# Edge messages from a per-node table in place of an outer product per edge

### What does this kernel compute?

```python
# layer 0; pair_indices = [src, dst]
edge_mats = (bond_features @ kernel + bias).reshape(e, d, d)     # e = 100000, d = 32
neighbors = atom_features[pair_indices[:, 1]]
transformed = jnp.einsum('eij,ej->ei', edge_mats, neighbors)
l0 = jax.ops.segment_sum(transformed, pair_indices[:, 0], num_segments=n_atoms)
x = _layernorm(x + l0)
# layer 1, untouched
feat = jnp.concatenate([x[src], edge_attr], axis=1)
m = relu(feat @ W1.T + b1)                                       # mean over dst, then W2, b2
x = _layernorm(x + relu(mean @ W2.T + b2))
```

### What was edited?

Preparation multiplies every node's features by the edge kernel and by the bias: 17 rows of 32 values for each node (one row for each bond feature and one for the bias), 25 TensorE steps of 128 nodes, each copied by ScalarE and stored to `edge_table` in DRAM, 3200 x 17 x 32 x 4 bytes. In the message stage a piece of 250 edges loads 384 consecutive rows of that table (22 nodes and a part of one), three rows to a partition. For each of three chunks of 128 rows TensorE spreads the bond features (and a one for the bias) to the rows, VectorE compares the edge's node with the row's node and multiplies by the spread bond in one instruction, and TensorE turns the product with the loaded rows as weights. The near branch is replaced by this one, called close; the far branch stays and does not run with these inputs.

```diff
+PIECE = 2 * EDGE_TILE            # 250 edges
+PIECES = SUPER // PIECE          # 4
+CLOSE_CHUNKS = 3
+CLOSE_ROWS = CLOSE_CHUNKS * 128
...
 # preparation
             @block.gpsimd
+                nc.gpsimd.memset(x_cols_sb[:, :], 0.0).then_inc(cols_cleared, 1)
...
+            @block.tensor
+            def _(pe):
+                pe.wait_ge(kernel_loaded, 32)
+                for h in range(NODE_TILES):
+                    if h >= EDGE_PS:
+                        pe.wait_ge(edge_copied, h - EDGE_PS + 1)
+                    for part in range(2):
+                        here = slice(part * ROW * D // 2, (part + 1) * ROW * D // 2)
+                        last = nc.tensor.matmul(edge_ps[:, h % EDGE_PS, part, 0:ROW * D // 2], x_cols_sb[:, h * NODE_TILE:(h + 1) * NODE_TILE],
+                                                node_kernel_sb[:, here], start=True, stop=True)
+                    last.then_inc(edge_made, 1)
...
             @block.scalar
+                for h in range(NODE_TILES):
+                    act.wait_ge(edge_made, h + 1)
+                    nc.scalar.activation(edge_rows[:, h, :].rearrange("p (a r) -> p a r", a=2), edge_ps[:, h % EDGE_PS, :, 0:ROW * D // 2],
+                                         ACT.Copy).then_inc(edge_copied, 1)
+                    if (h + 1) % STORE_TILES == 0:
+                        tiles = slice(h + 1 - STORE_TILES, h + 1)
+                        act.wait_ge(edge_copied, h + 1)
+                        act.dma_start(edge_table.rearrange("(h p r) d -> p h (r d)", p=NODE_TILE, r=ROW)[:, tiles, :], edge_rows[:, tiles, :]).then_inc(edge_stored, 16)
...
 # message_stage, the branch that runs
+        def sync_close(sp):
+            def body(s, slot):
...
+                if later:
+                    sp.wait_ge(product_done, s * CLOSE_CHUNKS - CLOSE_CHUNKS)
+                    sp.sem_inc(slot_free, 1)
+                sp.dma_start(index[:, slot, :], row_table[ROWS_DST_NEAR:ROWS_DST_NEAR + 1, bass.ds(start, SUPER)].partition_broadcast(128)).then_inc(index_loaded[slot], 16)
+                if later:
+                    store_bonds(sp, s, slot, before)
+                elif first_use(s):
+                    sp.wait_ge(bond_cleared, 2)
+                load_bonds(sp, slot, start)
+                if later:
+                    sp.wait_ge(turned_done, s * CLOSE_CHUNKS - CLOSE_CHUNKS)
+                    sp.sem_inc(slot_free, 1)
+                for w in range(PIECES):
+                    sp.dma_start(table_rows[:, slot, w, :, :], edge_table[bass.ds(first_rows[w], CLOSE_ROWS), :].rearrange("(p c) d -> p c d", c=CLOSE_CHUNKS)
+                                 ).then_inc(table_loaded[slot], 16)
...
+        def vector_close(dve):
+            def body(s, slot):
+                dve.wait_ge(index_loaded[slot], times(s, slot) * 16)
+                for c in range(CLOSE_CHUNKS):
+                    dve.wait_ge(spread_done, s * CLOSE_CHUNKS + c + 1)
+                    if not (isinstance(s, int) and s < 2):
+                        dve.wait_ge(turned_done, s * CLOSE_CHUNKS - 2 * CLOSE_CHUNKS + c + 1)
+                    by_group = lambda a: a.rearrange("p (k e) -> p k e", e=GROUP)
+                    nc.vector.scalar_tensor_tensor(out=by_group(product[:, slot, c, :]), in0=by_group(index[:, slot, :]), scalar=close_node[:, c:c + 1],
+                                                   in1=spread_ps[:, SUPER_GROUPS * c:SUPER_GROUPS * (c + 1), 0:GROUP],
+                                                   op0=ALU.is_equal, op1=ALU.mult).then_inc(product_done, 1)
...
+        def scalar_close(act):
+            def high(s, slot):
+                act.wait_ge(bond_loaded[slot], times(s, slot) * 16 * SPLIT)
+                if not (isinstance(s, int) and s < 2):
+                    act.wait_ge(spread_done, s * CLOSE_CHUNKS - CLOSE_CHUNKS)
+                    act.wait_ge(bond_stored[slot], times(s, slot) * 16 - 16)
+                nc.scalar.activation(bond[:, slot, :], bond_whole[:, slot, :], ACT.Copy).then_inc(bond_high, 1)
+
+            def copy_turned(s, slot):
+                act.wait_ge(turned_done, s * CLOSE_CHUNKS + CLOSE_CHUNKS)
+                nc.scalar.activation(turned[:, slot, :, :], turned_ps[:, 0:SUPER_GROUPS * EDGE_TILE].rearrange("p (j e) -> p j e", e=EDGE_TILE),
+                                     ACT.Copy).then_inc(turned_copied, 1)
+
+            def copy_sent(s):
+                act.wait_ge(send_done, s + 1)
...
+            def body(s, slot):
+                high(s, slot)
+                if not first_use(s):
+                    if not (isinstance(s, int) and s < 2):
+                        copy_sent(s - 2)
+                    copy_turned(s - 1, 1 - slot)
...
+        def tensor_close(pe):
+            def spread(s, slot, c):
+                for k in range(SUPER_GROUPS):
+                    last = nc.tensor.matmul(spread_ps[:, SUPER_GROUPS * c + k, 0:GROUP], spread_close_sb[:, c, :], bond[:, slot, k * GROUP:(k + 1) * GROUP],
+                                            start=True, stop=True)
+                last.then_inc(spread_done, 1)
+
+            def turn(s, slot, c):
+                for w in range(PIECES):
+                    last = nc.tensor.matmul(turned_ps[w * D:(w + 1) * D, 0:PIECE], table_rows[:, slot, w, c, :], product[:, slot, c, w * PIECE:(w + 1) * PIECE],
+                                            start=c == 0, stop=c == CLOSE_CHUNKS - 1, skip_group_check=True)
+                last.then_inc(turned_done, 1)
+
+            def send(s, slot):
+                pe.wait_ge(turned_copied, s + 1)
+                wait(pe, send_copied, s)
+                for j in range(2):
+                    last = nc.tensor.transpose(send_ps[:, j * 128:(j + 1) * 128], turned[:, slot, j, :], identity_sb[:, :])
+                last.then_inc(send_done, 1)
+
+            def body(s, slot):
+                pe.wait_ge(bond_split, s + 1)
+                for c in range(CLOSE_CHUNKS):
+                    if not first_use(s):
+                        pe.wait_ge(product_done, s * CLOSE_CHUNKS - CLOSE_CHUNKS + c + 1)
+                    spread(s, slot, c)
+                    if not first_use(s):
+                        if c == 0:
+                            pe.wait_ge(table_loaded[1 - slot], times(s - 1, 1 - slot) * 16 * PIECES)
+                            wait(pe, turned_copied, s - 1)
+                        turn(s - 1, 1 - slot, c)
+                    if c == 1 and not (isinstance(s, int) and s < 2):
+                        send(s - 2, slot)
...
+        def pool_close(pool):
+            def body(s, slot):
+                pool.wait_ge(bond_high, s + 1)
+                bond_low(slot)
```

More of the change, by code:

```diff
@@ L244, in _ @@
             @block.scalar
             def _(act):
[L246 to L271, removed]
@@ L275, in _ @@
+                act.wait_ge(nodes_loaded, 32)
                 for half in range(HALVES):
@@ L277, in _ @@
                     nc.scalar.activation(high_part, whole, ACT.Copy).then_inc(pairs_high, 1)
[L278 to L282, removed]
+                act.wait_ge(edge_stored, 16 * (NODE_TILES // STORE_TILES))
             @block.vector
@@ L318, in _ @@
                                             op0=ALU.mult, op1=ALU.add))
-                for g in range(PER):
-                    at = slice(g * GROUP, (g + 1) * GROUP)
-                    step(v.tensor_scalar(near_16[:, at], rows_f[:, 0, at], low[:, g:g + 1], None, ALU.subtract))
+                for p in range(PREP_PIECES):
+                    at = slice(p * PIECE, (p + 1) * PIECE)
+                    step(v.tensor_scalar(near_16[:, at], rows_f[:, 0, at], piece_low[:, p:p + 1], None, ALU.subtract))
                 v.sem_inc(rows_ready, 1)
@@ L405, in message_stage @@
         bias_done = sem(name("bias_done"))
-        bond_whole = sb(ctx, name("bond_whole"), [128, 2, SUPER], F32)
-        raw = sb(ctx, name("raw"), [128, SUPER], F32)
-        bond_stored = [sem(name(f"bond_stored{i}")) for i in range(2)]
-        features_used = x_spread
         SUPER_TILES = SUPER_GROUPS * GROUP_TILES
@@ L443, in body @@
-                sp.sem_inc(slot_free, 1)
-                sp.dma_start(index[:, slot, :], row_table[row:row + 1, bass.ds(start, SUPER)].partition_broadcast(128)).then_inc(index_loaded[slot], 16)
-                def load_bonds():
-                    if first_use(s):
-                        sp.wait_ge(bond_cleared, 1)
-                    elif not (isinstance(s, int) and s < 2):
-                        store_bonds(s, slot, before)
-                    sp.sem_inc(slot_free, 1)
-                    for at in BONDS_AT[:SPLIT]:
-                        sp.dma_start(bond_whole[at:at + BOND, slot, :], bond_rows[:, bass.ds(start, SUPER)]).then_inc(bond_loaded[slot], 16)
@@ new lines, in body @@
+                sp.sem_inc(slot_free, 1)
+                load_bonds(sp, slot, start)
+                wait(sp, gather_ready, s * SUPER_GROUPS - SUPER_GROUPS)
```

(115 more changed lines are left out.)

276 lines of the change are left out of this document (125 added, 151 removed).

### What does the profiler show before the change?

How to read it: one execution, slowest core, us unless ns; L and a number is a source line. 1 busy time by engine, 2 the same in 40 slices (tenths; PEclk the granted TensorE clock), 3 DMA queues, 4 the chain that set the end, 5 groups by cost and what they waited for, 6 DMA issues and landing times. The chain is left out here.

```text
span 2100.6 us, 45182 instructions
## 1 busy us (share of the span) xinstructions
PE 1872.5 (89%) x12850; PEld 1396.4 (66%) x12851; DVE 1731.8 (82%) x1916; ACT 1290.6 (61%) x1865; POOL 838.8 (40%) x537
## 2 busy tenths in 40 slices
PE   0899999999998999999999986999999999997554
PEld 0455555555556999999999984666666666665554
DVE  4799999999998999999999965777777777765995
ACT  1444444444446999999999953666666666655441
POOL 0344333333330000000000007888888888885551
PEclk9999999999998999999999988999999999999555
DMA  5333333333330000000000004444444444441000
GB/s 156 114 110 110 110 110 110 111 111 110 111 110 7 1 0 0 0 0 0 0 0 0 0 1 107 93 94 93 95 98 94 97 93 94 94 93 39 0 0 9
DMA packets 116965, 135.35 MB, mean 64 GB/s; under 512 B 43663, under 2 KB 101527, under 8 KB 116934
## 3 DMA queue, kind: packets, MB, share of 16 engines
q1 hardware_dynamic: 96400, 123.40, 21.7%
q0 software_dynamic: 19200, 10.07, 3.4%
q10 hardware_dynamic: 1334, 1.51, 0.2%
HBM read 115.82 MB, written 18.63 MB: 64 GB/s over the span
## 5 line engine op out<-in xcount | busy, mean ns | idle before, releaser
L883 PE MATMUL src_sums_ps<-src_place,src_masked 125*128 125x400 f32 x3200 | 582.6, 344 | 5.7 <-DVE src_place L844 5.7
L883 PEld LDWEIGHTS src_sums_ps<-src_place,src_masked 125*128 125x128 f32 x3200 | 582.2, 188 | 6.5 <-DVE src_masked L837 6.4
L1150 DVE TENSOR_SCALAR pick_m<-index_m,node_id 128x1000 fp32r<-128x1000 int16 x550 | 428.0, 830 | 183.1 <-PE gather_ps_m L1283 170.9
L1129 POOL DMA_INDIRECT node_rows_m<-hidden_table,src_id_m x400 | 527.4, 1319 | 121.8 <-issue 116.0
L501 DVE TENSOR_TENSOR outer_m<-bond_ps_m,x_sb_m 128x1000 f32<-128x1000 f32 x400 | 470.5, 1197 | 55.8 <-PE turned_ps_m L600 46.5
L1283 PE MATMUL gather_ps_m<-pick_m,pair_parts 128*128 128x500 f32 x1300 | 392.1, 417 | 9.7 <-DVE pick_m L1150 9.7
L687 POOL TENSOR_TENSOR bond_m<-bond_whole_m,bond_m 64x1000 fp32r<-64x1000 f32 x100 | 233.2, 2332 | 350.4 <-ACT bond_m L548 350.4
L805 ACT ACTIVATE src_place<-node_iota,src_quarter_col 125x800 fp32r<-125x800 int16 x300 | 287.8, 960 | 54.3 <-PE src_sums_ps L883 54.1
L844 DVE TENSOR_SCALAR src_place<-node_iota,src_quarter_col 125x800 fp32r<-125x800 int16 x500 | 299.0, 632 | 10.5 <-PE src_sums_ps L883 3.3
L1283 PEld LDWEIGHTS gather_ps_m<-pick_m,pair_parts 128*128 128x128 f32 x1300 | 225.4, 192 | 97.3 <-issue 44.3
L644 PE MATMUL bond_ps_m<-bond_m,spread_bond_sb 128*128 128x500 f32 x800 | 274.3, 424 | 2.6 <-POOL bond_m L687 2.4
(11 more groups left out here) (135 smaller groups left out, 1770.3 us busy)
## 6 DMA issues: line engine op xcount, KB each, us to landing
index_m<-row_table SPq DMA_DIRECT2D x150, 250.0 KB, 3.3
gathered_m<-window_table SPq DMA_DIRECT2D x200, 64.0 KB, 1.8
bond_whole_m<-bond_rows SPq DMA_DIRECT2D x200, 62.5 KB, 2.4
bond_parts_dram<-bond_m SPq DMA_DIRECT2D x100, 125.0 KB, 3.1
bond_m<-bond_parts_dram SPq DMA_DIRECT2D x100, 125.0 KB, 2.4
bond_m<-bond_parts_dram SPq DMA_DIRECT2D x200, 62.5 KB, 2.6
mask_m<-half_table SPq DMA_DIRECT2D x100, 125.0 KB, 2.9
node_rows_m<-hidden_table,src_id_m POOLq DMA_INDIRECT x400
```

The source lines that it names most:

```text
L883: last = nc.tensor.matmul(sums_ps[:, a, b, 0:HALF_QUARTER], masked[:, slot, t, 2 * a:2 * a + 2, :].rearrange("p q c -> p (q c)"), place[:, ...
L1129: pool.indirect_dma_start(node_rows[:, slot, t, :], None, hidden_table, bass.IndirectOffsetOnAxis(src_id[:, at:at + 1], 0)).then_inc(rows_ ...
L1150: nc.vector.tensor_scalar(pick[:, pick_slot(h), :], index[:, slot, :], node_id[:, h:h + 1], None, ALU.is_equal).then_inc(pick_ready, 1)
```

### What were the times without the change?

| | |
|---|---|
| median of 3 runs | 2101.85 us (2100.23 to 2102.14) |
| profiled execution | 2102.42 us, span 2100.6 us |
| mean granted TensorE clock | 0.947 |
| TensorE busy | 1872.5 us (89% of the span) |
| VectorE busy | 1731.8 us (82%) |
| ScalarE busy | 1290.6 us (61%) |
| GpSimd busy | 838.8 us (40%) |

### Faster or slower?

Slower: a run takes 21.7% more time than it did.

The changed kernel takes 2557.08 us (2555.82 to 2558.68) against 2101.04 us (2099.82 to 2102.14) on the same chip: 1.217 times as long, 95% interval 1.215 to 1.219. The profiled execution has a span of 2556.3 us and a mean granted clock of 0.822.

The account below looks back on a forecast made before the run. The prediction took a serial loop of TensorE, ScalarE and GpSimd to bound the message stage: 100 x (8.8 - 5.8) = +300 us, plus about 10 us of preparation, gave 2410 us, range 2240 to 2500.

Parts of the forecast that it names:

- The busy times would shrink: Message stage, per 1000 edges: VectorE swaps one-hot and four 1.20 us products for about 3.6 us; TensorE loses work too.
- TensorE, ScalarE and GpSimd run one after the other: Message stage: spreads and turns, copy 0.38, rounding 1.03, subtract 2.33 us in series, some 0.25 between: 7.2 to 7.9 us.
- TensorE's three pairs of spread and turn take at most 3.96 us, with overlap nearer 3.3: TensorE's part of a message round: 3 x (0.72 + 0.60) = 3.96 us at most, nearer 3.3 with overlap.
- full clock throughout: Message stage with TensorE's granted clock never halved: the low end of the range, 2240 us.
- the half-clock figure of 5.5 us: TensorE's part of a message round: its 3.3 us become about 5.5 at half clock, and a round 9.5.
- Half clock in most rounds, 8.8 us on average: Message stage: TensorE at granted clock 0.50 in most rounds, about 8.8 us against 5.8 a round, +300 us.
- Preparation about 10 us longer: Preparation: building and storing a table of 7 MB adds an estimated 10 us.
- The strongest way to a faster end: Message stage: waits close no loop, engines overlap, TensorE's 4.0 us a round sets about 1930 us; chance of faster 0.04.

Follow-up runs that it names:

- the fastest version: Changed kernel with ScalarE's and SyncE's orders moved, one address read, preparation reordered, bond transfers on ScalarE's queue behind the rounding: 1945.97 us, ratio 0.926.

### Why was the prediction wrong: right loop, TensorE's part too small?

The prediction was slower, 2410 us with a range of 2240 to 2500; measured were 2557.08 us, 456 us above the kernel before where the forecast had 309.

**Main cause of the measured outcome.** ScalarE copies one round's turned result before it rounds the next round's bonds; the copy waits for the last matmul of TensorE's round, and TensorE's next round waits for GpSimd's subtract of those rounded bonds. So 6.15 us of TensorE and about 4.1 us of copy, rounding and subtract follow one another, 10.26 us for 1000 edges where the engines overlapped in 5.80 before. The pause also costs TensorE its clock: it runs 5 of its 6 us at 1.2 GHz in every round. The runs show it. With SyncE's queue relieved the changed kernel takes 2551 us, and with ScalarE's rounding moved ahead of those copies as well 2042 us. Moving only that rounding behind the copies in the old kernel took it from 2103 to 2480 us. Filling the pause with matmuls of zeros, with SyncE's queue relieved, held TensorE at 2.4 GHz and took 2334 us: the clock is 217 us of the loss.

Point by point:

- *The busy times would shrink.* Right. VectorE has three instructions of 1.26 us a round (1.20 was forecast), TensorE at full clock 3.92 us. With the waits opened, preparation reordered and the three bond transfers on ScalarE's queue the same arithmetic takes 1946 us, 7.4% below the kernel before.
- *TensorE, ScalarE and GpSimd run one after the other.* Right, by the waits (GpSimd 620 us for ScalarE from 150 to 950 us, TensorE 315 us for GpSimd). Copy 0.38 and rounding 1.03 us came as read from the old trace, the subtract as 2.29 where 2.33 was read.
- *TensorE's three pairs of spread and turn take at most 3.96 us, with overlap nearer 3.3.* This step failed. At full clock the part measures 3.92 us. The three pairs take 3.68 us of it, so overlap takes off 0.28 us and not 0.66; and two transposes, which the sum left out without a reason, add 0.24. A round at full clock measured 7.9 us, the top of the 7.2 to 7.9 that were forecast. That 3.92 lies so near the 3.96 of the full rows is luck, for the two nearly cancel. Both the low end of 2240 us for "full clock throughout" (measured 2334) and the half-clock figure of 5.5 us were built on the 3.3. The ratio of 5.5 to 3.3 stood on no row when it was forecast; the runs bear it out, with 1.20 us for a pair of spreads at half clock and 0.72 at full.
- *Half clock in most rounds, 8.8 us on average.* Half clock was right, its share too small. The granted clock is 0.50 in the first 5 us of TensorE's part and 1.00 only in the last one, round after round, and 0.67 in the mean of the stage. The Trainium skill, in "TensorE: Matmul & The Clock Gate" under "HAM oscillation", tells of a loop whose waits, for transfers there, throttle the clock anew in every pass; the trace agrees, with 0.50 at the start of each round, and here the wait is for GpSimd's subtract. Beside a pause of 4 us, 8.8 us left 4.8 for TensorE's part, and it took 6.15. By an estimate, the forecast's own mix of clocks makes 3.92 x 4.8/3.3 = 5.7 us of the full part, so about 0.9 us of the 1.35 too little come from its length and the rest from the clock's share. The stage as a whole grew by 432 us where 300 were forecast: 132 of the miss of 147.
- *Preparation about 10 us longer.* It was 22.6 us, which makes 13 more of the miss. No row stood behind the 10. Building the table alone keeps TensorE busy from 8.0 to 53.7 us, 1.83 us for each of 25 tiles, and ScalarE's other work, with the stores and loads that wait for it, comes only behind that; the forecast named the stored bytes and not this. Doing ScalarE's other work between the tiles brought the start of the stage forward by 2 us.
- *Not seen at all: a second chain.* SyncE issued the bonds of a round only behind the addresses, index and tables of the one before. It is hidden in the changed kernel and so cost the prediction nothing, but it is why opening ScalarE's order alone gave 39 us (2518). SyncE's order and its one-instruction address read alone gave 6 us (2551). All of it together gave 515 us (2042). Of two serial chains of nearly equal length, mending one shows next to nothing.
- *The strongest way to a faster end, about 1930 us, if the engines overlapped.* It did not happen in the kernel as changed, but its size was right: with the waits opened 1946 us was measured, at 4.05 us a round.

Left open: why a table tile takes 1.83 us, and why, with ScalarE's work moved, four stores of preparation hold SyncE's queue for 8 us.

### What carries over to other kernels?

When a change makes every engine's work smaller, draw the loop once round: for each engine the instruction it must finish before it may serve the next round, in program order, and add up any cycle that closes over one round. A queue that is in order (ScalarE's copies, SyncE's loads) closes such loops without any wait in the code looking wrong; issue what starts the next round before what ends the last one. And price TensorE at the clock it will have with the pauses of the new loop, by summing full rows of every instruction of the part, the small ones too, not by the clock of the loop that is being replaced; take off for overlap only what a trace shows.

### What did the runs show of the hardware that was not expected?

- The clock made a pause cost about half as much again: holding TensorE at 2.4 GHz in the serial loop, by matmuls of zeros in its pause, saved 217 us of the 2551, against roughly 4 us x 100 of plain waiting.
- Four single reads of addresses by SyncE held its queue for 2.94 us a round, 0.73 us each; one read of all four held it for 0.77 us and took the round from 7.3 us (41 in 300 us) to 5.0.
- VectorE's one-hot (one tensor operand, input and output in SBUF) took 1.84 us when GpSimd's subtract was running, in the old kernel with its rounding moved, and 0.73 us in the old kernel as it was, where it runs just ahead of the subtract:

```profile
299.74 0.73 DVE L492 TENSOR_SCALAR pick_m<-index_m,window_id 128x1000 fp32r<-128x1000 int16 x1
```

The Trainium skill, in "SBUF — State Buffer" under "SBUF: two separate sides", says that GpSimd and some forms of VectorE instruction take a shared port pair as an exclusive lock, and that the one that comes second blocks fully. The trace agrees, since the one-hot started 1.0 us into the subtract and ended 0.5 us after it; no row shows whether the one-hot is of such a form. The new compare-and-multiply, which reads one operand from PSUM, kept its 1.20 us beside a running subtract (3.59 us for three in the fastest version).
